# Queries and keys of a batch projected once, their rows repeated by transfers on the chip

**Trace summary.** The page is one execution under the profiler, slowest core; times in us unless marked ns, Lnnn a source line. Parts: engine busy times, 40 slices in busy tenths (PEclk is TensorE's granted clock), DMA queues, the critical chain, the costliest instruction groups (busy, mean ns, idle before and its releaser), DMA issues.

```text
span 1625.8 us, 20122 instructions
## 1 busy us (share of the span) xinstructions
PE 1376.8 (85%) x7422; PEld 871.3 (54%) x7422; DVE 705.8 (43%) x1703; ACT 495.1 (30%) x822; POOL 239.5 (15%) x269
## 2 busy tenths in 40 slices
PE   2589399997788997889999999778988799998868
PEld 2254277775344444448888888535547634343334
DVE  3543645556554443325444445345233354334131
ACT  0033122222232333324444444223311133313341
POOL 4100011110000000013555555400000100000000
PEclk9598799999666988769999999878979889855676
DMA  3000011111000000000111111300001000000000
GB/s 102 0 0 1 1 30 34 39 34 48 1 1 0 1 1 1 0 0 30 54 42 42 42 43 54 86 1 1 0 1 52 27 1 1 1 1 1 0 0 14
DMA packets 23375, 31.93 MB, mean 20 GB/s; under 512 B 6335, under 2 KB 18806, under 8 KB 23312
## 3 DMA queue, kind: packets, MB, share of 16 engines
q1 hardware_dynamic: 23312, 31.06, 6.4%
HBM read 30.53 MB, written 0.52 MB: 19 GB/s over the span
## 4 chain that ended last, share of the span: by engine, by line
PE 68%; DVE 14%; ACT 6%; issue 4%; DMA 4%; POOL 3%; SPq 1%; ACTq 0%; DVEq 0%; POOLq 0%
PE PAIR L899 11%; PE PAIR L646 6%; PE BANK L820 6%; PE PAIR L792 5%; PE BANK L990 4%; PE BANK L931 4%; DMA ring<-in_stream 3%; ACT probs L1171 3%; PE PAIR L706 3%; PE BANK L646 3%; PE PAIR L756 3%; DVE negmax L1537 2%; PE PAIR L803 2%; PE PAIR L798 2%; PE BANK L865 2%
## 5 line engine op out<-in xcount | busy, mean ns | idle before, releaser
L1171 ACT ACTIVATE probs<-PAIR 128x512 f32<-128x512 f32 (+4 forms) x386 | 269.4, 702 | 483.0 <-PE PAIR L798 170.4
L1537 DVE TENSOR_REDUCE negmax<-PAIR 128x8 f32<-128x616 f32 (+4 forms) x176 | 141.8, 817 | 189.2 <-PE PAIR L765 154.9
L646 PE MATMUL PAIR<-filler 128*128 128x512 bf16 x512 | 201.9, 436 | 20.6 <-ACT probs L1171 15.9
L899 PE MATMUL PAIR<-qst 128*128 128x512 f32 x388 | 169.8, 438 | 11.5 <-DVE combB L1937 4.6
L2167 POOL TENSOR_SCALAR vareps<-meanvar 128x4 f32<-128x4 f32 x24 | 5.5, 229 | 1010.5 <-DVE meanvar L1474 1010.5
L899 PE MATMUL PAIR<-kst,qst 128*128 128x512 f32 x388 | 153.7, 396 | 0.0
L899 PE MATMUL PAIR<-qst,kst 128*128 128x512 f32 x388 | 153.7, 396 | 0.0
L1961 DVE TENSOR_TENSOR probs<-probs,PAIR 128x512 f32<-128x512 f32 x128 | 87.9, 687 | 144.7 <-ACT probs L1171 140.8
L990 PEld LDWEIGHTS BANK<-ring,probs 128*128 128x128 f32 x1024 | 131.3, 191 | 26.6 <-DVE probs L1961 14.9
L990 PE MATMUL BANK<-ring,probs 128*128 128x128 f32 x1024 | 137.1, 277 | 9.4 <-ACT probs L1171 9.4
L646 PEld LDWEIGHTS PAIR<-filler 128*128 128x128 bf16 x512 | 53.9, 106 | 113.2 <-issue 47.5
(11 more groups left out here) (304 smaller groups left out, 1976.2 us busy)
## 6 DMA issues: line engine op xcount, KB each, us to landing
ring<-in_stream SPq DMA_DIRECT2D x16, 768.0 KB, 4.3
ring<-in_stream SPq DMA_DIRECT2D x33, 192.0 KB, 2.3
ring<-in_stream SPq DMA_DIRECT2D x8, 512.0 KB, 3.7
w_wk<-in_wk SPq DMA_DIRECT2D x4, 256.0 KB
gammarow<-in_gamma SPq DMA_DIRECT2D x16, 64.0 KB, 3.0
w_wq<-in_wq SPq DMA_DIRECT2D x3, 256.0 KB
X<-in_x SPq DMA_DIRECT2D x1, 512.0 KB, 4.1
out<-X SPq DMA_DIRECT2D x2, 256.0 KB, 2.3
```

The costliest lines, as they stand in the source:

```text
L646: mm(bank, filler[:, 0:P], filler[:, :], start=True, stop=True, skip_group_check=True)
L899: last = mm(dst, r32(left[i]), r32(right[j]), start=start and n == 0, stop=stop and n == 2, skip_group_check=True)
L1171: return nc.scalar.activation(out, in_, func, bias=bias, scale=scale)
L1537: V.tensor_reduce(dst, src, AX, ALU.max, negate=True).then_inc(*max_read.tick(s, b, *at))
```

**Starting point.**

- median of 3 runs: 1627.37 us (1625.77 to 1631.02)
- the profiled execution: 1627.48 us, its span 1625.8 us
- PE busy: 1376.8 us, 85%
- DVE, ACT, POOL busy: 705.8, 495.1, 239.5 us
- granted PE clock, mean: 0.849 of full speed
- chain of work that ended last: PE 68%, DVE 14%, ACT 6%, issue 4%, DMA 4%
- attention stretches, PE clock: 0.85 (75 to 185 us), 0.80 (395 to 635), 0.68 (635 to 710), 0.84 (1093 to 1203), 0.76 (1290 to 1500), 0.69 (1500 to 1626)

**Computes.**

```python
x = x + _L0_xattn_ref(_layernorm(x), ctx, ctx, mask, W_q, W_k, W_v, W_o)              # stage 1
x = x + _L1_attn_ref(_layernorm(x), W_kqv, W_proj, q_norm_w, k_norm_w)                # stage 3, rotary + rms norm
x = x + _L1_xattn_ref(_layernorm(x), ctx, W_kv, W_q, W_proj, b_proj)                  # stage 4
x = x + _L2_xattn_ref(_layernorm(x), ctx, ctx, fside, in_w, in_b, out_w, out_b, ...)  # stage 7
x = x + _L3_attn_ref(_layernorm(x), Wq, bq, Wk, bk, Wv, bv, Wo, bo, W_cross, shift_weights, gate)  # stage 9
x = x + _L3_xattn_ref(_layernorm(x), ctx, ctx, Wq, Wk, Wv, gq, bq, gk, bk, Wo, bo)    # stage 10, head norm, sigmoid
...
# each of them, per head h:
q = query @ qw.T + qb
k = key @ kw.T + kb
scores = einsum('bhqd,bhkd->bhqk', q, k) * scaling   # + mask or bias
attn = softmax(scores)                               # sigmoid in stage 10
out = einsum('bhqk,bhkd->bhqd', attn, v) @ out_w.T + out_b
```

**Patch.** Weights are laid out once. Each batch's queries, and its keys, are projected by one matmul (or transposed by four transposes) into a single PSUM bank; ACT writes their high parts and DVE their low parts into the tile split, and transfers on the chip, all issued by SP in program order, copy 32 partitions of split to every fourth partition of a quad of qst or kst: 8 transfers for the two copies of high parts (or low, by the copy) and 4 for the other, each of 32 rows of up to 2 KB. The row of a head's block that holds the maximum is now every block's row 3; for each batch of queries one more transfer clears rows, and before stages 1, 3, 7 and 9 a transfer a batch writes the unit rows of kst. The first maximum of a batch on PE, and the spread of keys on ACT, wait for these transfers. Context values and keys are projected before the layer norm. ACT waits, before it rounds the next batch, until the transfers of the last one have read split. The experts' weight transfers stand in the same queue, and are reordered around these.

```diff
-AUG = 24
+AUG = 3
...
-    put(1, "wq_1", stack_columns(i["L0_xattn_W_q"].T))
+    put(1, "wq_1", i["L0_xattn_W_q"].T)
...
     if cfg["cross"]:
-        steps += [("context",)]
-        if cfg.get("heads"):
-            steps += [("root", "k"), ("stack", "k", 0)]
...
+        steps = [("values",)] + ([("tokens", "k"), ("root", "k")] if cfg.get("heads") else []) + [("project", "k")] + NORM
     else:
-        steps += [("values",), ("stack", "k", 0), ("stack", "k", 1)]
+        steps = NORM + [("values",)]
     if cfg.get("mixed"):
-        steps += [("mix",)]
+        steps += [("project", "k"), ("mix",), ("project", "q")]
+    elif not cfg.get("heads"):
+        steps += [("project", "q")]
+    elif cfg["cross"]:
+        steps += [("tokens", "q"), ("root", "q"), ("project", "q")]
     else:
-        steps += [("stack", "q", 0), ("stack", "q", 1)]
+        steps += [("tokens", "q"), ("root", "q"), ("tokens", "k"), ("project", "q"), ("root", "k"), ("project", "k")]
...
+            def unit_rows(s):
+
+                sp.wait_ge(*x_new.at(*UNIT[s]))
+                for b in range(B):
+                    sp.dma_start(kst[AUG:P:4, b, :, :].rearrange("p g (a n) -> p (g a) n", n=P),
+                                 W["unit"][:, :].unsqueeze(1).to_broadcast([PER * HD, QUADS * SEQ // P, P]))\
+                        .then_inc(s_unit.sem, 16)
+
+            def stack(s, b, which):
+
+                dst = qst if which == "q" else kst
+                n = 0 if which == "q" else 1
+                w = SEQ if which == "q" or not ATTN[s]["cross"] else NCTX if ATTN[s].get("heads") else NCTXP
+                sp.wait_ge(*high_ready.at(s, b, which))
+                if which == "q":
+                    every = 4 if s == 1 else ROWS
+                    sp.dma_start(qst[AUG:P:every, b, :, :].rearrange("p g (a n) -> p (g a) n", n=P),
+                                 zeros[0:P // every, :].unsqueeze(1).to_broadcast([P // every, QUADS * SEQ // P, P]))\
+                        .then_inc(stacked[b, which].sem, 16)
+                for low_part in range(2):
+                    if low_part:
+                        sp.wait_ge(*low_ready.at(s, b, which))
+                    for c in range(3):
+                        if low_part == (c == 2 if which == "q" else c == 1):
+                            for g in range(QUADS):
+                                sp.dma_start(dst[c:P:4, b, g, 0:w], split[ROWS * g:ROWS * (g + 1), n, low_part, 0:w])\
+                                    .then_inc(stacked[b, which].sem, 16)
...
-            def stack(s, b, which, gp):
-
-                slot = pairs.take(pe, stack_ready, (s, b, which, gp), ("stack", s, b, which, gp))
+            def project(s, b, which):
+
...
-                    if not cfg["cross"] and b == 0 and gp == 0:
-                        busy(PAIR[:, 2 * slot, :], 10)
                     pe.wait_ge(*tok_stacked.at(s, b, which))
...
-                        for r in range(2):
-                            for t in range(TPB):
-                                last = tr(PAIR[:, 2 * slot + r, col(t)], tokst[:, t, col(2 * gp + r)], ident[:, :])
+                    for t in range(TPB):
+                        last = tr(BANK[:, slot, col(t)], tokst[:, t, part], ident[:, :])
...
-                    for r in range(2):
-                        last = mm(PAIR[:, 2 * slot + r, :], w[:, 2 * gp + r, :], x, start=True, stop=True)
-                last.then_inc(*proj_psum.tick(s, b, which, gp))
+                    last = mm(BANK[:, slot, :], W[f"w{which}_{s}"][:, :], xnT[:, half(b)], start=True, stop=True)
+                last.then_inc(*proj_psum.tick(s, b, which))
...
                 if first:
-                    pe.wait_ge(*stack_ready.at(s, b, "q", 1))
-                    pe.wait_ge(*(spread_ready.at(s, b) if cfg["cross"] else stack_ready.at(s, b, "k", 1)))
+                    pe.wait_ge(*stacked[b, "q"].at(s))
+                    pe.wait_ge(*stacked[b, "k"].at(s))
+                    if s in UNIT:
+                        pe.wait_ge(*s_unit.at(s))
+                    if cfg["cross"]:
+                        pe.wait_ge(*spread_ready.at(s, b))
...
+            def high_parts(s, b, which):
+
+                made = [k for k in high_ready.made if k[2] == which]
+                if made:
+                    act.wait_ge(*stacked[made[-1][1], which].at(made[-1][0]))
+                act.wait_ge(*proj_psum.at(s, b, which))
...
+                act_fn(r32(split[:, n, 0, 0:w]), BANK[:, banks.of("project", s, b, which), 0:w], ACT.Identity, bias=bias)\
+                    .then_inc(*high_ready.tick(s, b, which))
...
+            def low_parts(s, b, which):
+
+                v.wait_ge(*high_ready.at(s, b, which))
...
+                    last = V.tensor_tensor(dst, src, high_part, ALU.subtract)
+                last.then_inc(*low_ready.tick(s, b, which))
```

More of the change, by code:

```diff
@@ L253, in __init__ @@
         self.count, self.base, self.planned, self.made = count, base, planned, {}
-        self.readers = [None] * count
+        self.readers = [[] for _ in range(count)]
     def take(self, pe, reader, step, use):
@@ L258, in take @@
         self.made[use] = slot = self.base + n
-        if self.readers[n] is not None:
-            before, then = self.readers[n]
+        for before, then in self.readers[n]:
             pe.wait_ge(*before.at(*then))
-        self.readers[n] = (reader, step)
+        self.readers[n] = [(reader, step)]
         return slot
@@ L332, in emit @@
                 continue
-            uses = 1 if step[0] in ("score", "max", "back", "tokens", "stack") or step == ("product",) else                 int(step[0] == "context")
+            uses = 1 if step[0] in ("score", "max", "back", "tokens") or step == ("product",) else 0
             if uses:
@@ L503, in build @@
          aside_scalar, aside_pool) = [S[n] for n in names]
+        stacked = {(b, w): Arrivals(plain(f"stacked_{w}{b}")) for b in range(B) for w in "qk"}
+        for s in ATTN:
+            for b in range(B):
+                stacked[b, "q"].expect(3 * QUADS + 1, s)
+                stacked[b, "k"].expect(3 * QUADS, s)
+        s_unit = Arrivals(plain("unit_rows_set"))
+        UNIT = {1: (0, 1), 3: (2, 1), 7: (5, 1), 9: (8, 1)}
+        for s in UNIT:
+            s_unit.expect(B, s)
         def r32(ap):
@@ new lines, in stacks, with load_pairs @@
+            def stacks(stages):
+                for kind, s, b, step in order:
+                    if kind == "prepare" and step[0] == "project" and s in stages:
+                        if s in UNIT and b == 0 and step[1] == "k":
+                            unit_rows(s)
+                        stack(s, b, step[1])
+            if STAGES > 1:
+                sp.wait_ge(*loaded(-1))
+                sp.wait_ge(*consts.at("all"))
+            def load_pairs(i, ks=range(4), first=False):
+                for k in ks:
@@ L615, in load_expert @@
                 sp.dma_start(gammarow[:, k, :], dram["gamma"][e].partition_broadcast(P)).then_inc(m1_gamma[k], 16)
+            if moe0:
+                sp.dma_start(ring0[:, 3, :, :], dram["stream0"][0]).then_inc(m0_load[3], 16)
+                load_pairs(0, range(3), True)
             if moe1:
@@ L618, in _ @@
                 load_expert(1, 1, True)
+            stacks((1,))
+            if moe0:
+                load_pairs(0, range(3, 4), True)
+                with sp.Fori(1, PAIRS0 // 4) as i:
+                    load_pairs(i)
+            stacks((3, 4))
+            if moe1:
                 with sp.Fori(1, E1 // 2) as i:
@@ L628, in _ @@
                 for e in range(E2):
+                    if e == 2:
+                        stacks((7,))
                     if e >= 2:
@@ L631, in _ @@
                     sp.dma_start(ring2[:, e % 2, 0:2, :], dram["stream2"][e]).then_inc(m2_load[e % 2], 16)
+            stacks((9, 10))
             for b in range(B):
@@ L665, in tokens_by @@
                 return ins
[L667 to L681, removed]
@@ new lines, in project @@
+                elif cfg.get("mixed") and which == "q":
+                    pe.wait_ge(*mixed_ready.at(s))
+                    pe.wait_ge(*qc_ready.at(s, b))
+                slot = banks.take(pe, low_ready, (s, b, which), ("project", s, b, which))
+                part = slice(0, D) if which == "q" else slice(D, 2 * D)
+                if cfg.get("heads") and cfg["cross"] and which == "k":
+                    last = tr(BANK[:, slot, 0:NCTX], tokst[0:NCTX, 0, part], ident[0:NCTX, 0:NCTX])
+                elif cfg.get("heads"):
+                    for t in range(TPB):
+                        last = tr(BANK[:, slot, col(t)], tokst[:, t, part], ident[:, :])
+                elif cfg.get("mixed") and which == "q":
+                    last = mm(BANK[:, slot, :], W[f"cross_{s}"][:, :], tq[:, b, :], start=True, stop=True)
+                elif cfg["cross"] and which == "k":
```

(87 more changed lines are left out.)

170 lines of the change are left out of this document (39 added, 131 removed).

**Predicted.** PE's fixed order was taken to bound the kernel where the change acts. From 1627 us, 62 us go and 36 us come back, giving 1601 us, with a range of 1572 to 1642 us.

**Effect.** The edit cost 3.2% of the run time.

The changed kernel takes 1684.39 us (median of 4, 1674.47 to 1700.17) against 1628.02 us (median of 4, 1625.77 to 1631.02): a ratio of 1.0325, 95% interval 1.0271 to 1.0378. By the medians it is 56 us slower, by the ratio 53 us, where 1601 us was forecast.

A forecast was written before the change was run, and what follows sets the result against it.

The forecast's parts named there:

- PE's projections lie on the path: At the entries of stages 1, 3, 7 and 9 nothing covers the preparation; projections stand in the chain, 8.62 us in stage 1.
- what goes is about 62 us: Gross gain: projection passes some 32 us, transposes about 12, context keys' extra matmuls 5, ACT and DVE stack work about 13.
- about 36 us come back: Cost of bare transfers at four entries, two short cross batches and stage 9's queue, ACT's wait, and a lower PE clock.
- The price of one stack: Twelve or thirteen transfers behind one another land in about 5 us, from a fixed 1.7 us plus 0.3 us per 64 KB more.
- two short batches: Two short cross batches with preparation squeezed into a few units, where the last queries' transfers stand bare, within the 36 us.
- A lower clock after longer gaps: PE's clock falls after longer gaps; part of the 36 us that come back, with no size of its own.
- The strongest way to the other side: Small transfers cost SP or the queue twice the estimate, 10 us or more a stack: about 1650 us; slower overall had 0.20.
- ACT's wait in order: ACT waits in order for the last stack to leave before it rounds the next; part of the 36 us.

**Why the prediction was wrong.**

**The main cause.** The change made its copies with twelve or thirteen transfers a stack (a batch's queries or keys), issued one behind another by SP, and these stand bare ahead of PE. Most issues took SP 0.59 us, 0.64 us from start to start, at 10 KB as at 64 KB, so at stage 7 twelve of them took 7.8 us and the thirteenth landed 2.1 us after its start. PE stood 85.1 us in ten waits for such stacks. With one transfer for four and the same bytes the loss fell from 3.25% to 1.24% of the kernel before; with the same number of transfers and an eighth of the columns, for the queries outside stage 1 and for stage 9's keys, it stayed at 3.48%. A second and smaller part is PE's lower clock: filler matmuls in the same waits gave 29 us back with no transfer changed.

**That PE's projections lie on the path, and what goes is about 62 us: right.** With the projection done once and nothing sent anywhere the kernel took 1575.0 us, 3.3% or 54 us less than before (the interval is 38 to 70 us). About 5 us of extra clears stand in it that the measured kernel doesn't have.

**That about 36 us come back: wrong, the step that failed.** From the kernel without transfers (0.967 of the time before) to the changed one (1.033) are 6.6 points, 107 us. Three things were missed in it:

- The price of one stack. A fixed 1.7 us and 0.3 us for each 64 KB more was read off the landing of single large weight transfers, 2.3 us for 192 KB and 4.3 us for 768 KB, which gave 5 us for a stack. The two rows really give 0.22 us for 64 KB and 4.3 to 4.5 us for a stack, but that slip is small beside the miss. Those rows price bytes and landing, of one transfer at a time; nothing in them tells what twelve issues in a row cost. The trace before has single issues of weight transfers at 0.33 us of SP's time, which for twelve would have given an estimate of 4 us; an issue of these copies took 0.59 us. A stack of queries took 9.9 us at stage 7. The Trainium skill, page "SBUF — State Buffer", section "The DMA setup-cost knee", counts a fixed cost of roughly 2 us for a transfer, mostly completion, with setup as the smaller part; the landing, 1.75 us for 8 KB and 2.09 us for 64 KB from the start of the issue, is near it, and the trace adds that SP's part is the one that is paid again for every transfer. The page "DMA: Bandwidth & Descriptors" of the Trainium skill, "Rules for kernel authors", says to coalesce many small transfers, and the run with a quarter as many transfers agrees: 33 us less.
- The number of bare stacks. The forecast had the last queries at four entries and in two short batches, and took keys projected ahead of the layer norm as covered. They weren't: the tile split had one place for both batches' keys, so ACT stood 8.7 us at stage 7 for the first batch's transfers, DVE and the one PSUM bank behind it, and PE 8.8 us ahead of the norm's transposes. With a place for each batch in split the kernel took 1662.4 us, a ratio of 1.020, and PE's waits fell by 19.5 us. The forecast did name ACT's wait in order, but not what hangs on it.
- The clock. A lower clock after longer gaps was one clause inside the 36 us, without a size. With filler matmuls in the same waits the ratio fell from 1.0325 to 1.0146, 29 us, while nothing else was changed, and the granted clock rose from about 0.82 to 0.84 or 0.85. In the 35 us of stage 7's entry, which held 13.9 us of matmuls, the mean clock was 0.60 of full speed; in the kernel before the entry took 23.1 us, held 19.1 us of matmuls and had 0.77. The Trainium skill, page "TensorE: Matmul & The Clock Gate", Part 1, says that the throttled state is the default and that activity releases it. The two entries agree with it. What followed differed from stage to stage: the first batch of stage 9 took 122.0 us for 109.2 behind its entry, at 0.75 for 0.89, while behind stage 7's entry both kernels took 87 us at 0.86 or 0.87. The clock and the issue are two costs and mostly add: one transfer a copy and fillers together gave 0.9997 (0.9951 to 1.0043), from the six of eleven executions that had a clock of 0.831 or more.

**The strongest way to the other side: the right mechanism at 1650 us, still 34 us short.** It was "many small transfers cost SP twice my estimate each". A stack did take twice the estimate. The forecast gave all slower outcomes 20%, where the profile before had no row of a small transfer issued back to back with others; a sum whose largest new term rests on no such row deserves more on that side and a wider range.

**What stays open.** PE's ten waits are 85 us of the 107. The rest fits a lower clock in some of the attention behind the entries (stage 9's first batch: PE busy 114 us for 94 us in equal work, at 0.75 for the 0.97 of the kernel without transfers). How much of it is the wait and how much is scatter wasn't separated stage by stage, and the kernel without transfers computes on mostly zeros, whose effect on the clock no run shows. Why 16 of 288 issues took 0.8 to 1.9 us is open too. Issuing half the transfers from a second engine was not tried; the page "DMA: Bandwidth & Descriptors" of the Trainium skill says that it would save issue time alone, which is the time that counts here.

**What to carry to other kernels.**

When transfers on the chip replace repeated work, price them by count first: all issues in a row on one engine but the last, times the time from one to the next, plus one landing, and only then by bytes. Then walk from the source tile back: if a staging tile has one place, every producer that is next in it waits for the landing, and an engine that works in order passes that on to work which has nothing to do with it. And a wait in front of TensorE can cost twice, once as time and once as a lower clock behind it: here it did in stage 9 and not in stage 7, which the granted clock behind each wait tells. Where it does, part of it can be had back with filler matmuls before the wait itself is mended.

**What the runs showed of the hardware.**

- The issue of a copy on the chip took SP 0.59 us in the median, 0.64 us from start to start, and didn't follow its bytes: two transfers of 256 KB took 1.33 us, twelve of 64 KB 7.8 us, twelve of 8 KB 7.78 us, and two stacks of keys, twenty-four transfers with a wait among them, 17.22 us at 9.8 KB each and 17.20 us at 64 KB each. Weight transfers of 192 to 768 KB took 0.33 us each.
- A few issues took much longer: 16 of 288 in the changed kernel took 0.82 to 1.94 us, and the third of three copies of 256 KB took 1.82 us, where the first took 0.63.
- The landing, counted from the start of the issue, was 1.75 us at 8 KB and 2.09 us at 64 KB behind such a row of issues. It was 5.57 us for the last of three transfers of 256 KB issued within 4 us: behind the longer row of issues the moving had been covered.
- The time of one and the same kernel follows its mean granted clock. The changed one took 1674.47 us at 0.822 and 1687.39 us at 0.816; with one transfer a copy and fillers it took 1619.78 us at 0.848 and 1670.78 us at 0.810. A comparison within 1% needs several executions of each.
